# Right rows of the last edge stage: scattered to first edges and carried along runs, in place of a gather for each edge

**Profile.** One profiled execution on the slowest core, in us unless ns is written; L12 is line 12 of the kernel. 1 busy time (PEld: TensorE's weight loads), 2 busy tenths in 40 slices (PEclk: granted clock), 3 DMA queues, 4 the chain that ended last, 5 costly groups with the idle time before them and its releaser, 6 DMA issues. The chain is left out here.

```text
span 3660.8 us, 61938 instructions
## 1 busy us (share of the span) xinstructions
PE 2747.6 (75%) x11423; PEld 1956.7 (53%) x11423; DVE 2514.1 (69%) x11340; ACT 2066.9 (56%) x6533; POOL 2691.5 (74%) x2654
## 2 busy tenths in 40 slices
PE   5888898988868999899998677666766775555554
PEld 4667677767745666566665455555555554122221
DVE  5777777777766666666666465656556665688888
ACT  1333332323229998999999544444444443577777
POOL 5777777777748777777777577777777775777774
PEclk9999998999979999999999655555555555677676
DMA  2444444444435555555555333333333332566665
GB/s 85 137 137 137 137 137 136 137 136 137 137 110 171 192 187 195 181 191 191 187 195 175 120 102 104 104 104 99 102 104 101 103 102 89 157 202 198 199 201 170
DMA packets 265286, 529.89 MB, mean 145 GB/s; under 512 B 58189, under 2 KB 60945, under 8 KB 264993
## 3 DMA queue, kind: packets, MB, share of 16 engines
q1 hardware_dynamic: 189585, 371.09, 29.7%
q0 software_dynamic: 75408, 156.24, 16.2%
HBM read 293.21 MB, written 233.89 MB: 144 GB/s over the span
## 5 line engine op out<-in xcount | busy, mean ns | idle before, releaser
L632 POOL DMA_INDIRECT arena<-xl_d,srcs x392 | 409.4, 1044 | 135.4 <-issue 118.9
L661 POOL DMA_INDIRECT arena<-gat_d,a_lasti x392 | 396.9, 1013 | 127.0 <-issue 121.8
L565 POOL DMA_INDIRECT arena<-in_x,srcs x392 | 376.4, 960 | 144.3 <-issue 144.3
L570 POOL DMA_INDIRECT arena<-in_x,dsts x392 | 386.2, 985 | 119.6 <-issue 101.0
L687 ACT ACTIVATE arena<-arena,b_nbias,b_rstd 128x128 f32<-128x128 f32 x1176 | 463.9, 499 | 5.1 <-DVE b_nbias L970 5.1
L1537 PE MATMUL bank<-att,arena 128*128 128x4 f32 x784 | 224.4, 357 | 320.5 <-ACT arena L1320 320.5
L1537 PEld LDWEIGHTS bank<-att,arena 128*128 128x128 f32 x784 | 209.7, 327 | 474.8 <-ACT arena L1320 474.8
L632 POOL DMA_INDIRECT arena<-xr_d,dsts x392 | 373.8, 954 | 119.6 <-issue 81.1
L598 POOL DMA_INDIRECT arena<-agg_d,a_lasti x392 | 375.0, 957 | 106.8 <-issue 92.0
L1412 PE MATMUL bank<-ident,arena 128*128 128x128 f32 x1568 | 254.1, 288 | 212.7 <-DMA arena<-in_x,srcs 147.6
L1560 PE MATMUL bank<-arena,ident 128*128 128x512 f32 x196 | 171.2, 971 | 259.2 <-DVE arena L1160 259.2
(11 more groups left out here) (237 smaller groups left out, 7395.7 us busy)
## 6 DMA issues: line engine op xcount, KB each, us to landing
state_d<-arena SPq DMA_DIRECT2D x98, 520.0 KB
gat_d<-arena SPq DMA_DIRECT2D x98, 272.0 KB, 2.4
agg_d<-arena SPq DMA_DIRECT2D x98, 256.0 KB
arena<-in_xT SPq DMA_DIRECT2D x98, 256.0 KB, 4.3
arena<-in_x SPq DMA_DIRECT2D x98, 256.0 KB
x_d<-arena SPq DMA_DIRECT2D x98, 256.0 KB, 3.0
xl_d<-arena SPq DMA_DIRECT2D x98, 256.0 KB
xr_d<-arena SPq DMA_DIRECT2D x98, 256.0 KB
```

The lines of the kernel that those rows point to most:

```text
L565: eng.indirect_dma_start(a.xs[ring(s, GATHERED)][:, j * P:(j + 1) * P], None, t["x"][:, :], bass.IndirectOffsetOnAxis(ap=srcs[:, at_col + ...
L570: eng.indirect_dma_start(a.xd[ring(s, GATHERED)][:, j * QCOL:j * QCOL + P], None, t["x"][:, :], bass.IndirectOffsetOnAxis(ap=dsts[:, at_co ...
L632: eng.indirect_dma_start(buf[ring(s, GATHERED)][:, j * P:(j + 1) * P], None, tab[:, :], bass.IndirectOffsetOnAxis(ap=col[:, at_col + j:at_ ...
L661: eng.indirect_dma_start(d.g[s % 4][:, j * GROW:(j + 1) * GROW], None, gat_d[:, :], bass.IndirectOffsetOnAxis(ap=a.lasti[:, n:n + 1].bitca ...
```

**Starting point.**

| what | value |
|---|---|
| time, median of 3 runs | 3663.58 us (3660.94 to 3664.05) |
| time of the profiled execution | 3662.64 us, its span 3660.8 us |
| busy: TensorE, VectorE, ScalarE, GpSimd | 75%, 69%, 56%, 74% of the span |
| indirect transfers (queue q0) | 156.24 MB, 16.2% of 16 DMA engines' span |
| direct transfers (queue q1) | 371.09 MB, 29.7% |

**Computes.**

```python
src, dst = edge_index + loops               # 50000 edges, sorted by dst, and one loop per node
h  = relu(layernorm(x) * gamma + beta)
xl = (h @ W_l + b_l).reshape(n, 4, 32)      # left rows
xr = (h @ W_r + b_r).reshape(n, 4, 32)      # right rows
feat  = leaky_relu(xl[src] + xr[dst], 0.2)
e     = einsum('ehc,hc->eh', feat, att)
alpha = softmax of e over the edges of one dst
out   = segment_sum(alpha * xl[src], dst)
```

**Change tried.** The rows of xr are no longer gathered for each edge. Stage A stores zeros over two tables with one row for each edge. Stage B scatters each node's xr row to the row of the node's first edge (a node without edges goes to a spare row), even lanes into one table and odd lanes into the other; each scatter waits for the one before it in its table. Stage C loads both tables densely, adds them on GpSimd, and VectorE carries the row along the run: where an edge has the destination of the edge before it (`same` is 1), the earlier row is added to the zeros there. The first edge of each partition is gathered once. In B the three elementwise operations of GpSimd go to VectorE, and the first layer norm's statistics are taken one step earlier. The load of the `xb` rows in B moves by one step.

```diff
 # SyncE, stage A
+    for tab in firsts_d:
+        eng.dma_start(tab[bass.ds(at(g, W), W), :].rearrange("(p j) f -> p j f", p=P),
+                      fill[:, 0:P].unsqueeze(1).to_broadcast([P, LANES, P])).then_inc(a.zeroed, 16)
 # SyncE, stage C
+    if since(s, 2):
+        eng.wait_ge(c.joined, total(back(s, 2), 1))
+    for n, tab in enumerate(firsts_d):
+        eng.dma_start(lanes(c.raw[k][:, n * W:(n + 1) * W]), tab[0:NP, :].rearrange("(p c) f -> p c f", p=P)[:, bass.ds(at(s, LANES), LANES), :]).then_inc(c.raw_in[k], 16)
 # GpSimd, stage B
+    g = back(s, 7)
+    for j in range(LANES):
...
             eng.indirect_dma_start(
                 b.agg[k][:, j * P:(j + 1) * P], None, agg_d[:, :],
...
+        if active(g):
+            n, half = at(g, LANES) + j, j % 2
+            if j == 0:
+                eng.wait_ge(b.lr_ready, total(g, 2))
+            if j >= 2 or since(g, 1):
+                eng.wait_ge(b.scattered[half], part(g, 32, 16 * (j // 2)))
+            eng.sem_inc(b.go, 1)
+            eng.indirect_dma_start(
+                firsts_d[half][:, :], bass.IndirectOffsetOnAxis(ap=a.firsti[:, n:n + 1].bitcast(U32), axis=0),
+                b.xr[parity(g)][:, j * P:(j + 1) * P], None,
+            ).then_inc(b.scattered[half], 16)
-    eng.tensor_tensor(lanes(b.y3[k]), lanes(b.z2), rows[:, 1:2, :].to_broadcast([P, LANES, P]), ALU.mult)
-    eng.tensor_tensor(b.y3[k], b.y3[k], b.xb[ring(g, GATHERED)], ALU.add)
-    eng.tensor_tensor(lanes(b.xb[ring(g, GATHERED)]), lanes(b.xb[ring(g, GATHERED)]), rows[:, 2:3, :].to_broadcast([P, LANES, P]), ALU.add)
 # VectorE, stage B: the same three operations, behind the wait for
 # ScalarE's second normalising of the same step
+    eng.tensor_tensor(lanes(b.xb[n]), lanes(b.xb[n]), rows[:, 2:3, :].to_broadcast([P, LANES, P]), ALU.add)
...
+    for half in range(2):
+        eng.wait_ge(b.scattered[half], total(back(g, 2), 32))
...
+    eng.wait_ge(b.ln[1].applied, total(g, LANES))
+    eng.tensor_tensor(lanes(b.y3[k]), lanes(b.z2), rows[:, 1:2, :].to_broadcast([P, LANES, P]), ALU.mult)
+    eng.wait_ge(b.y3_ready, part(g, 3, 2))
+    eng.tensor_tensor(b.y3[k], b.y3[k], b.xb[ring(g, GATHERED)], ALU.add)
 # GpSimd, stage C
-    for tab, col, buf, done in ((xl_d, srcs, c.xl, c.src_in), (xr_d, dsts, c.xr, c.dst_in)):
-        for j in range(LANES): gather of tab by col
+    for j in range(LANES): gather of xl_d by srcs
+    eng.wait_ge(c.raw_in[k], slot(s, 32))
+    if since(s, 3):
+        eng.wait_ge(c.feats, total(back(s, 3), 4))
+    eng.tensor_tensor(c.xr[ring(s, GATHERED)], c.raw[k][:, 0:W], c.raw[k][:, W:2 * W], ALU.add).then_inc(c.joined, 1)
 # VectorE, stage C, ahead of the scores of block g
+    eng.wait_ge(c.joined, total(g, 1))
+    for j in range(LANES):
...
+        eng.wait_ge(c.filled, part(g, LANES, j))
+        eng.scalar_tensor_tensor(out=row[:, j, :], in0=row[:, j - 1, :] if j else older[:, LANES - 1, :], scalar=same[:, bass.ds(at(g, LANES) + j, 1)],
+                                 in1=row[:, j, :], op0=ALU.mult, op1=ALU.add).then_inc(c.filled, 1)
```

More of the change, by code:

```diff
@@ L30 @@
 EA0, ONE = 32, 64
-N_MEMSETS, N_PREP, SOFT, N_FIX = 21, 28, 10, 27
+N_MEMSETS, N_PREP, SOFT, N_FIX = 21, 30, 10, 27
 NORM_LAG = (2, 4, 5, 5)
@@ L135, in build @@
         xr_d = nc.dram_tensor("xr_d", (NP, P), F32, kind="Internal").ap()
+        firsts_d = [nc.dram_tensor(f"firsts{k}_d", (NP + P, P), F32, kind="Internal").ap() for k in range(2)]
         h1T_d = nc.dram_tensor("h1T_d", (P, NP), F32, kind="Internal").ap()
@@ L231, in build @@
         a.lasti = sb("a_lasti", [P, RUN], I32)
+        a.firsti = sb("a_firsti", [P, RUN], I32)
+        a.zeroed = sem("a_zeroed")
+        same = sb("same", [P, RUN])
         a.hot = [sb(f"a_hot{k}", [P, LANES, P + RUN], F16) for k in range(2)]
@@ L285, in build @@
         c.z = tile()
+        c.raw = tile2(P, 2 * W)
+        c.raw_in = sem2("c_raw_in")
+        c.joined = sem("c_joined")
         c.pv = tile2()
@@ L290, in build @@
         c.gap = sb("c_gap", [P, 2 * EC])
+        c.first = sb("c_first", [P, P])
+        c.first_in = sem("c_first_in")
+        c.filled = sem("c_filled")
         c.aged = sb("c_aged", [P, 2, P])
@@ L318, in build @@
         c.src_in = sem2("c_src_in")
-        c.dst_in = sem2("c_dst_in")
         c.stored = sem2("c_stored")
@@ L371, in build @@
         b.lr_out = sem2("b_lr_out")
+        b.scattered = sem2("b_scattered")
         d = Phase()
@@ L420, in wait_node_stores @@
                 eng.wait_ge(b.h1T_out[k], 16 * BLOCKS // 2)
+                eng.wait_ge(b.scattered[k], 16 * LANES * BLOCKS // 2)
         def heads(ap):
@@ L465, in _ @@
                 eng.dma_start(dst, src).then_inc(loaded, 16)
+            eng.wait_ge(memset_done, N_MEMSETS)
             def a_step(s):
@@ L492, in b_step @@
                     eng.dma_start(b.xT[k], t["xT"][:, bass.ds(at(s, W), W)]).then_inc(b.node_in[k], 16)
-                g = back(s, 2)
+                g = back(s, 3)
                 if active(g):
@@ L587, in _ @@
             eng.wait_ge(a.closed, 16)
-            eng.wait_ge(a.placed, 14)
+            eng.wait_ge(a.placed, 17)
             eng.wait_ge(a.dummy_stored, 16)
+            eng.wait_ge(a.zeroed, 32 * BLOCKS)
             def b_step(s):
[L592 to L597, removed]
+                g = back(s, 7)
+                for j in range(LANES):
+                    if active(s):
+                        k, n = parity(s), at(s, LANES) + j
+                        if j == 0:
+                            if since(s, 2):
+                                eng.wait_ge(b.y_ready, total(back(s, 2), 1))
+                            eng.sem_inc(b.go, 1)
@@ L598, in b_step @@
                         eng.indirect_dma_start(
                             b.agg[k][:, j * P:(j + 1) * P], None, agg_d[:, :],
-                            bass.IndirectOffsetOnAxis(ap=a.lasti[:, at_col + j:at_col + j + 1].bitcast(U32), axis=0),
+                            bass.IndirectOffsetOnAxis(ap=a.lasti[:, n:n + 1].bitcast(U32), axis=0),
                         ).then_inc(b.agg_in[k], 16)
[L602 to L616, removed]
+                    if active(g):
+                        n, half = at(g, LANES) + j, j % 2
+                        if j == 0:
+                            eng.wait_ge(b.lr_ready, total(g, 2))
+                        if j >= 2 or since(g, 1):
+                            eng.wait_ge(b.scattered[half], part(g, 32, 16 * (j // 2)))
+                        eng.sem_inc(b.go, 1)
+                        eng.indirect_dma_start(
+                            firsts_d[half][:, :], bass.IndirectOffsetOnAxis(ap=a.firsti[:, n:n + 1].bitcast(U32), axis=0),
+                            b.xr[parity(g)][:, j * P:(j + 1) * P], None,
+                        ).then_inc(b.scattered[half], 16)
@@ L617, in _ @@
             all_steps(B_LAGS, b_step)
             wait_node_stores(eng)
+            eng.sem_inc(c.go, 1)
+            eng.indirect_dma_start(
+                c.first[:, :], None, xr_d[:, :],
+                bass.IndirectOffsetOnAxis(ap=dsts[:, 0:1].bitcast(U32), axis=0),
+            ).then_inc(c.first_in, 16)
             def c_step(s):
@@ L624, in c_step @@
                         eng.wait_ge(c.src_in[k], slot(back(s, 2), 16 * LANES))
-                        eng.wait_ge(c.dst_in[k], slot(back(s, 2), 16 * LANES))
                     if since(s, GATHERED):
@@ L629, in c_step @@
                     eng.sem_inc(c.go, 1)
-                    for tab, col, buf, done in ((xl_d, srcs, c.xl, c.src_in), (xr_d, dsts, c.xr, c.dst_in)):
[L631 to L635, removed]
+                    for j in range(LANES):
+                        eng.indirect_dma_start(
+                            c.xl[ring(s, GATHERED)][:, j * P:(j + 1) * P], None, xl_d[:, :],
+                            bass.IndirectOffsetOnAxis(ap=srcs[:, at_col + j:at_col + j + 1].bitcast(U32), axis=0),
+                        ).then_inc(c.src_in[k], 16)
+                    eng.wait_ge(c.raw_in[k], slot(s, 32))
+                    if since(s, 3):
+                        eng.wait_ge(c.feats, total(back(s, 3), 4))
+                    eng.tensor_tensor(c.xr[ring(s, GATHERED)], c.raw[k][:, 0:W], c.raw[k][:, W:2 * W], ALU.add).then_inc(c.joined, 1)
             all_steps(C_LAGS, c_step)
@@ L730, in _ @@
             eng.tensor_scalar(scalec[:, :], scalec[:, :], 0.5, None, ALU.mult).then_inc(prep_dve, 1)
+            eng.memset(same[:, 0:1], 0.0).then_inc(prep_dve, 1)
+            eng.tensor_tensor(same[:, 1:RUN], dstf[:, 1:RUN], dstf[:, 0:RUN - 1], ALU.is_equal).then_inc(prep_dve, 1)
             eng.tensor_tensor(wskip[:, :], wskip[:, :], ident[:, :], ALU.add).then_inc(prep_dve, 1)
@@ L923, in _ @@
                                      op0=ALU.mult, op1=ALU.add).then_inc(a.fix_dve, 1)
+            eng.tensor_scalar(a.cum[:, 0:RUN], a.cum[:, 0:RUN], runbase[:, 1:2], None, ALU.subtract).then_inc(a.placed, 1)
+            eng.wait_ge(a.placed, 15)
```

(36 more changed lines are left out.)

**Estimate beforehand.** GpSimd was taken to set the last edge stage's pace before the change, VectorE after it. The terms -178 + 95 + 5 = -78 us gave 3585 us, between 3515 and 3665.

**After the run.** New time over old: 1.0195, so slower.

The changed kernel takes 3733.44 us (median of 4 runs, 3729.78 to 3739.63) against 3663.82 us before (median of 4): a ratio of 1.0195, with a 95% interval of 1.0178 to 1.0212. It is slower by about 70 us, outside the forecast range and on the other side. The profiled execution took 3739.63 us, its span 3737.8 us.

The account below looks back on a forecast made before the run.

Parts of the forecast that it names:

- -178 us in the last edge stage: Last edge stage: four of eight gathers go, VectorE then sets the step, 1.8 us less in each of 98 steps.
- +95 us in the node stage: Node stage: step goes from 9.6 to an estimated 10.6 us, +1.0 us in each of 98 steps.
- +5 us for the zero stores: First edge stage: zero stores load the DMA, whose share is 0.43, while GpSimd sets the pace; +5 us.
- VectorE's step in the last edge stage: Last edge stage: VectorE's 7.25 us without its wait plus 1.3 us for four operations, 8.6 us, sets the step.
- The carry: Last edge stage: four dependent 128x128 VectorE operations at 0.29 us with gaps of 0.03, 1.3 us a step.
- GpSimd's addition: Last edge stage: one 128x512 addition, 1.27 us of GpSimd's time, beside four remaining gathers; 6.5 us a step together.
- The old part of the step: Last edge stage: VectorE's step without its wait for gathered rows, 10.42 - 3.17 = 7.25 us.
- the allowance for the loop: Node stage: ScalarE's normalising waits in a loop for VectorE's three added operations, 2.1 us; step estimated at 10.6 us.
- The way to a slower end: Node stage: scatters land after some 7 us, two in turn make the step 14 us, +430 us; chance of slower 0.11.
- A rival that fell: Last edge stage, rival in the follow-up: dense loads' round trip sets the step, 10.0 us or more without carry; no chance given.

**Why the prediction was wrong.**

The forecast was 3585 us, between 3515 and 3665, from three terms: -178 us in the last edge stage, where four of eight gathers go, +95 us in the node stage, which takes the scatters, and +5 us for the zero stores. Measured: 3733.44 us after 3663.82, with -20, +90.5 and -1.3 us.

**The main cause.** The change moves GpSimd transfers from one stage to another. In the node stage the four scatters went to GpSimd, which had only 1.0 us of a 9.6 us step left there, and the stage lost 90.5 us. In the last edge stage GpSimd did get free, but VectorE took over as the limit at nearly the same step: 10.27 us, where the gathers had allowed 10.44 and the forecast said 8.6. So 77 us more, by the traces, are 90.5 lost, 20 gained, and some us in stages that the change scarcely touches.

**The step that failed: VectorE's step in the last edge stage, put at 8.6 us.** It was taken as the step of 10.42 us, less the wait of 3.17 us for gathered rows, plus four operations at the 0.32 us of the neighbouring ones (8.53 by these terms, taken as 8.6). That VectorE would set the step was right; its size was not, in three places.

- *The carry: 1.71 us a step and not 1.3.* With the four operations left out the step fell from 10.27 to 8.56 us. They are scalar_tensor_tensor with a scalar from memory at 0.353 us, not tensor_tensor at 0.292, and in the loop, where the scalar's address comes from a register, they start about 0.48 us apart, against 0.39 with the loop written out.
- *GpSimd's addition: 0.74 us a step and not 0.* It had been priced as GpSimd's time alone. With the addition left out the step fell to 9.53 us and the held-up operations were short again (the scan of 20 columns 200 ns, after 386). A VectorE operation with two inputs in SBUF that begins while it runs stands still until it ends: a scan of 0.2 us lasted 1.30 us beside an addition of 1.26. The Trainium skill, page "SBUF — State Buffer", section "Who interferes with whom", says that a VectorE instruction with two SBUF inputs contends with a GpSimd instruction that reads SBUF, and that the later one blocks fully; the trace agrees, to the length of one addition.
- *The loop: 0.42 us a step at its heads, and more in gaps.* A wait that is taken off also covers what would have been idle under it. VectorE stands 3.2 us at each head of its loop over eight steps, which in the kernel before lay under the wait for the gathers. With VectorE's steps written out, the changed kernel's stage fell by 128 us, to a step of 8.96 us, and its time to 3606.95 us, 1.5% under the kernel before; the same edit in the kernel before gave 17 us in that stage, and against that kernel (3648.57 us) the change is worth 42 us. The Trainium skill, page "Runtime: NRT & Kernel Launch", section "Instruction fetch mechanics", says that a taken branch to a target outside the fetched window stalls until it is fetched; the trace agrees so far: in each of the ten stalls between 2300 and 3100 us, behind the loop's branch, the profile has an 8 KB packet of the instruction queue, begun 0.9 to 1.4 us into the stall. Whether that packet is what VectorE stands for is not shown by itself.

The three come to 0.41 + 0.74 + 0.42 = 1.57 us of the 1.67 that the step was too short. They are not quite additive, since a shorter step moves the addition against other instructions. The old part of the step had been read rightly: 8.56 us without the four operations, less 0.74 and 0.42, leaves 7.40, where the forecast had 7.25.

**The node stage came out, its size in part by luck.** A step of 10.6 us had been forecast: 10.1 for eight transfers at the pace of the first edge stage, and an estimated half a microsecond above that, for the loop of VectorE and ScalarE. It is 10.45, and all of it is eight transfers, at 1.02 us and some 0.29 us of issue between them; from 1500 to 2000 us GpSimd waits for no other engine, so the allowance for the loop covered transfers that were priced too low. With the scatters left out the stage fell by 72 of the 90.5 us, to a step of 9.78 us with ScalarE 91% busy. The other 18 us stay with the rest of the change there, such as the three operations that went to VectorE; no run shows which part.

**The zero stores were right.** They raised the DMA share of the first edge stage from 0.43 to 0.60 and cost nothing: the stage took 1066.3 us after 1067.6, and GpSimd issued 80 transfers in 100 us, after 79.

**The way to a slower end that the forecast named was not the one.** It was that scatters land so late that their chain sets the node step. GpSimd waited 11.9 us of 500 for them. By the trace a scatter landed some 2.5 to 3 us after it began (the medians of the two tables, the longest 5.6 us) and not after 7, and the next one in its table began 5.2 us after it. Scatters without that chain were not tried; but eight gathers, which have no such chain, had taken 10.44 us in the last edge stage before.

**A rival that fell.** GpSimd waits 4.2 us a step for the dense loads, which looks like the new limit of the last edge stage. It is slack: with the loads unchanged and the carry left out, the step fell by 1.7 us.

**What to carry to other kernels.**

When the limit of a stage moves to another engine, that engine's step is not its old step less its wait: what stood under the wait (loop heads, register addresses) comes to light, and elementwise work put on GpSimd beside it can hold up VectorE operations with two SBUF inputs. So price the new limit by the issue intervals of like instructions in a like loop, not by their durations, and look whether writing the loop out pays only there, as it did here. Moving an engine's work to another stage is a sum of two stages: the one that received it lost 90.5 us here, for it had 1.0 us of a step left, and the one that gave it away gained 20 us, or 147.5 with VectorE's loop written out.

**What the runs showed of the hardware.**

An indirect scatter of 128 rows of 512 bytes costs GpSimd what a gather of them does: 1018 against 1021 ns, and about 0.3 us of issue.

The hold-up between the engines goes by the instruction's operands. The 128x512 reduction, which has one SBUF input, took 688 ns both with and without the addition on GpSimd; the 128x512 product ahead of it, with two, had a mean of 732 ns with it and 692 without, the scan 386 and 200, the 128x16 addition of the scores 462 and 176. The reduction ran wholly inside an addition of GpSimd more than once, at 686 to 689 ns. The hold-up works in the other direction too: an addition that began 0.06 us after the product lasted 1.75 us instead of 1.26. The number of inputs may not be all: in the run without the carry a 128x8 copy from SBUF to SBUF, with one input, began 0.13 us into an addition and once lasted 1.16 us for its usual 0.18.

A loop over eight steps cost VectorE about 1.3 us a step in all (10.27 to 8.96 us written out), of which the heads are 0.42; the rest is spread as gaps of 0.1 to 0.5 us before instructions. The same loop in the kernel before cost 0.58 us a step (10.44 to 10.27, and 0.41 us more of waiting).
